# Stack buffers filled once in an earlier stage, and a feed-forward handed on in pieces

## The diff under test

The constant parts are written once, in stage 3: the memsets of VectorE between two of its steps there, those of GpSimd as soon as stage 2 has ended, the mask rows by SyncE behind the stage's weight loads. The buffers of stages 3 and 5 now begin behind the stacks' constant buffers in the arena. The stacks' heads only wait. In the feed-forward the first of an f1 item's two matmuls, and the first of its two gelus, raise semaphores of their own (f1_first, hid_first), so gelu starts on the first half and f2 takes each quarter of the hidden layer as it comes; ScalarE loads the gelu table ahead of its wait for the first matmul.

```diff
     return {"msplit": {"split": 4}, "turn": {"e": 1}, "tail": {"e": 1, "tail": 1}, "pv": {"pv": 1}, "pvt": {"pvt": 1},
             "evac": {"evac": 1}, "sel": {"e": 1}, "inv": {"inv": 1}, "hi": {"hi": 1}, "out": {"s": 1}, "center": {"e": 1, "sq": 1},
             "var": {"e": 1, "rstd": 1}, "apply": {"ln": 1, "scaled": 0 if item[-1] == 3 else 1}, "proj": {"s": 2, "rope": 1}, "vals": {"e": 1},
-            "gain": {"s": 1, "bias": 1}, "biasf": {"bias": 1}, "ktail": {"ktail": 1}, "f1": {"e": 1}, "f2": {"s": 1}}[kind]
+            "gain": {"s": 1, "bias": 1}, "biasf": {"bias": 1}, "ktail": {"ktail": 1}, "f1": {"e": 1, "first": 1}, "f2": {"s": 1}}[kind]
 
 
 COUNTED = ["s", "e", "group", "hi", "c", "q0", "k0", "q1", "k1", "row0", "row1", "chunk", "tail", "ktail", "split", "pv", "pvt",
-           "evac", "inv", "sq", "rstd", "ln", "scaled", "rope", "bias", "n0", "n1", "n2", "self", "cross", "sout", "cout", "ffn"]
+           "evac", "inv", "sq", "rstd", "ln", "scaled", "rope", "first", "bias", "n0", "n1", "n2", "self", "cross", "sout", "cout", "ffn"]
 
 
 class Stretch:
...
         squared, rstd_ready, scaled, ln_applied = (sem(n) for n in ("squared", "rstd_ready", "scaled", "ln_applied"))
         rope_sum, part_hi, part_mid, part_rem, part_lo = (sem(n) for n in (
             "rope_sum", "part_hi", "part_mid", "part_rem", "part_lo"))
+        f1_first, hid_first = sem("f1_first"), sem("hid_first")
         bias_copied = sem("bias_copied")
         max_row = [sem(f"max_row{i}") for i in range(2)]
 
...
                     t = 2 * half + i
                     mm = pe.matmul(e_bank(slot)[:, S * i:S * (i + 1)], w[:, W_F1 + P * t:W_F1 + P * (t + 1)], cols(xn, b),
                                    start=True, stop=True)
+                    if i == 0:
+                        mm.then_inc(f1_first, 1)
                 mm.then_inc(e_full, 1 + z.skipped("e", it))
 
             def f2(it):
                 b = it[1]
                 slot, at = z.use("s", it)
-                pe.wait_ge(e_free, z.after("e", ("f1", b, 1), it))
                 pe.wait_ge(s_free, z.room("s", it, 1))
                 for t in range(FT):
+                    if t % 2 == 0:
+                        pe.wait_ge(hid_first, z.after("first", ("f1", b, t // 2), it))
+                    else:
+                        pe.wait_ge(e_free, z.after("e", ("f1", b, t // 2), it))
                     mm = pe.matmul(s_bank(slot), w[:, W_F2 + P * t:W_F2 + P * (t + 1)], hid[:, t, :], start=(t == 0),
                                    stop=(t == FT - 1))
                 mm.then_inc(s_full, 1 + z.skipped("s", it))
...
             def f1(it):
                 _, b, half = it
                 slot, at = z.use("e", it)
+                if half == 0:
+                    act.preload_act_table_set("gelu_and_others")
                 act.wait_ge(bias_copied, z.ahead("bias", it))
-                act.wait_ge(e_full, at + 1)
                 for i in range(2):
                     t = 2 * half + i
+                    if i == 0:
+                        act.wait_ge(f1_first, z.ahead("first", it) + 1)
+                    else:
+                        act.wait_ge(e_full, at + 1)
                     op = act.activation(hid[:, t, :], e_bank(slot)[:, S * i:S * (i + 1)], ACT.Gelu, bias=bias_f[:, t:t + 1])
-                op.then_inc(e_free, 1 + z.skipped("e", it))
+                    op.then_inc(e_free if i else hid_first, 1 + (z.skipped("e", it) if i else 0))
                 if half == 1:
                     both_log_and_exp(act)
 
...
                     sp.dma_start(wh2[head_rows(r), q, 3 * P:4 * P], head[0:DH2, 3 * DH2:3 * DH2 + P]).then_inc(w_pair2[q], 16)
 
 
-        used[0] = 0
+        used[0] = stack_consts_end
         rw3 = carve(8)
         rb3 = carve(8)
         iota3 = carve(8)
...
                 ve.wait_ge(s3["low"], b + 1)
                 ve.wait_ge(s3["spread_mm"], b + 1)
                 ve.tensor_tensor(cols(masked3, b), bank(6 + b), cols(low3, b), ALU.mult).then_inc(s3["masked"], 1)
+            ve.memset(vaug[:, :, :, :, :], 0.0).then_inc(v_zeroed, 1)
+            ve.memset(vaugc[:, :, :], 0.0).then_inc(v_zeroed, 1)
+            ve.memset(vtail[:, :, :], 0.0).then_inc(v_zeroed, 1)
+            ve.wait_ge(v_zeroed, 3)
+            for i in range(2):
+                ve.memset(vaug.rearrange("p b t (e i j) c -> p (b t e) i j c", i=2, j=4)[:, :, i, :, 16 * i + HD:16 * i + HD + 1],
+                          1.0).then_inc(setup_done, 1)
+                ve.memset(vaugc.rearrange("p b (e i j) c -> p (b e) i j c", i=2, j=4)[:, :, i, :, 16 * i + HD:16 * i + HD + 1],
+                          1.0).then_inc(setup_done, 1)
+            for q in range(4):
+                i, p, rows = q // 2, q % 2, slice(32 * q, 32 * q + 32)
+                ve.memset(vtail.rearrange("p b (e i j) c -> p (b e) i j c", i=2, j=4)
+                          [rows, :, i, 2 * p:2 * p + 2, 16 * i + HD:16 * i + HD + 1], 1.0).then_inc(setup_done, 1)
             for b in range(B):
                 ve.wait_ge(s3["out_mm"], b + 1)
                 ve.scalar_tensor_tensor(cols(x, b), bank(4 + b), vec3[:, 4:5], cols(x, b), ALU.add, ALU.add)\
                   .then_inc(x_ready, 1)
+
+        SETUP = 8
+        rows_made = sem("rows_made")
+
+        def b3_pool(gp, c):
+            x_is(c["x"])(gp, 1)
+            for a in (*qst, *kst, *kstc):
+                gp.memset(a[:, :, :], 1.0).then_inc(rows_made, 1)
+            for a in ktail:
+                gp.memset(a[:, :, :], 0.0).then_inc(rows_made, 1)
 
         def b3_sp(sp, c):
             x_is(c["x"])(sp, 1)
...
                               ("wo3", wo3[:, :, :]), ("spread3", spread3), ("vec3", vec3[:, 0:5])):
                 src = dram[name].rearrange("p (t n) -> p t n", t=FT) if name == "wo3" else dram[name]
                 sp.dma_start(dst[0:8, :] if name == "spread3" else dst, src).then_inc(s3["loaded"], 16)
-
-
-        used[0] = 0
+            sp.wait_ge(mask_made, 3)
+            sp.wait_ge(rows_made, 6)
+            for b in range(B):
+                for r in range(2):
+                    row = 64 * r + ROW_MASK
+                    sp.dma_start(kst[b][row:row + 1, :, :],
+                                 mask_row[b:b + 1, 0:S].unsqueeze(1).broadcast_to([1, IDX, S])).then_inc(const_rows, 16)
+                    sp.dma_start(kstc[b][row:row + 1, :, :],
+                                 mask_row[b:b + 1, S:S + CPAD].unsqueeze(1).broadcast_to([1, IDX, CPAD])).then_inc(const_rows, 16)
+
+
+        used[0] = stack_consts_end
         FI = 3
         WT5 = 2 * FI + FI
         NB5 = WT5 * P // 32
...
 
         def stack_pe(pe, c):
             x_is(c["x"])(pe, 1)
-            pe.wait_ge(setup_done, c["setup"])
+            pe.wait_ge(setup_done, SETUP)
+            pe.wait_ge(rows_made, 8)
             pe.wait_ge(selector_moved, 16)
-            pe.wait_ge(const_rows, 16 * 4 * B * c["stacks"])
+            pe.wait_ge(const_rows, 16 * 4 * B)
             stack_walk(pe, c, lambda z, l: stack_pe_items(pe, z))
 
         def stack_act(act, c):
-            act.wait_ge(setup_done, c["setup"])
+            act.wait_ge(setup_done, SETUP)
             stack_walk(act, c, lambda z, l: stack_act_items(act, z))
 
         def stack_dve(ve, c):
             x_is(c["x"])(ve, 1)
-            ve.memset(vaug[:, :, :, :, :], 0.0).then_inc(v_zeroed, 1)
-            ve.memset(vaugc[:, :, :], 0.0).then_inc(v_zeroed, 1)
-            ve.memset(vtail[:, :, :], 0.0).then_inc(v_zeroed, 1)
-            ve.wait_ge(v_zeroed, 3 * c["stacks"])
-            for i in range(2):
-                ve.memset(vaug.rearrange("p b t (e i j) c -> p (b t e) i j c", i=2, j=4)[:, :, i, :, 16 * i + HD:16 * i + HD + 1],
-                          1.0).then_inc(setup_done, 1)
-                ve.memset(vaugc.rearrange("p b (e i j) c -> p (b e) i j c", i=2, j=4)[:, :, i, :, 16 * i + HD:16 * i + HD + 1],
-                          1.0).then_inc(setup_done, 1)
-            for q in range(4):
-                i, p, rows = q // 2, q % 2, slice(32 * q, 32 * q + 32)
-                ve.memset(vtail.rearrange("p b (e i j) c -> p (b e) i j c", i=2, j=4)
-                          [rows, :, i, 2 * p:2 * p + 2, 16 * i + HD:16 * i + HD + 1], 1.0).then_inc(setup_done, 1)
             ve.wait_ge(bias_ready, 1)
             stack_walk(ve, c, lambda z, l: stack_dve_items(ve, z, l))
             ve.wait_ge(s_free, c["stretches"]["end"]["s"])
...
 
         def stack_pool(gp, c):
             x_is(c["x"])(gp, 1)
-            for a in ktail:
-                gp.memset(a[:, :, :], 0.0).then_inc(setup_done, 1)
-            for a in (*qst, *kst, *kstc):
-                gp.memset(a[:, :, :], 1.0).then_inc(setup_done, 1)
-            if c["stacks"] == 1:
-                gp.wait_ge(loaded, LOADED)
-                for dst, src in ((mask_row[:, 0:S], mask_u8[:, 0:S]), (mask_row[:, S:S + CTX], mask_u8[:, S:S + CTX])):
```

(21 more changed lines are left out.)

## What the kernel has to compute

```python
def _L2_xcond_ref(x, noise_emb, context, src_mask, ctx_mask, ...):
    NL, D, H, DFF = (6, 128, 16, 512)
    ...
    for i in range(NL):
        xn = _adaln(x, noise_emb, n1_w[i], n1_b[i])
        q, k, v = jnp.split(xn @ qkv_w[i].T, 3, axis=-1)
        q = _rope(q.reshape(B, L, H, HD)); k = _rope(k.reshape(B, L, H, HD)); v = v.reshape(B, L, H, HD)
        x = x + _attn(q, k, v, src_mask).reshape(B, L, D) @ so_w[i].T
        xn = _adaln(x, noise_emb, n2_w[i], n2_b[i])
        ...
        x = x + _attn(q, k, v, ctx_mask).reshape(B, L, D) @ co_w[i].T
        xn = _adaln(x, noise_emb, n3_w[i], n3_b[i])
        h = jax.nn.gelu(xn @ f1_w[i].T + f1_b[i], approximate=False)
        x = x + (h @ f2_w[i].T + f2_b[i])
    return x
...
x = x + _L1_xcond_ref(...)   # stage 2
x = x + _L1_ffn_ref(...)     # stage 3
x = x + _L2_xcond_ref(...)   # stage 4, a stack
x = x + _L2_ffn_ref(...)     # stage 5
x = x + _L3_xcond_ref(...)   # stage 6, a stack
x = x + _L3_ffn_ref(...)     # stage 7
```

## Baseline

| | before |
|---|---|
| median of 3 executions | 3810.31 us (3807.06 to 3817.44) |
| profiled execution, its own time | 3800.29 us |
| its span | 3798.5 us |
| mean granted TensorE clock | 0.902 |
| PE busy | 3001.4 us (79%) |
| DVE busy | 2000.6 us (53%) |
| ACT busy | 1909.7 us (50%) |
| POOL busy | 825.8 us (22%) |
| chain that ended last | PE 64%, DVE 16%, ACT 7%, issue 6%, POOL 4% |

### Its profile

The page is one execution under the profiler, slowest core; times in us unless marked ns, Lnnn a source line. Parts: engine busy times, 40 slices in busy tenths (PEclk is TensorE's granted clock), DMA queues, the critical chain, the costliest instruction groups (busy, mean ns, idle before and its releaser), DMA issues.

```text
span 3798.5 us, 49696 instructions
## 1 busy us (share of the span) xinstructions
PE 3001.4 (79%) x15209; PEld 990.3 (26%) x15209; DVE 2000.6 (53%) x3449; ACT 1909.7 (50%) x2691; POOL 825.8 (22%) x1335
## 2 busy tenths in 40 slices
PE   6698999966878788787878732878878787888866
PEld 2243333322222222222222211222222222222225
DVE  3313444316658375655747354847566483756624
ACT  4443333324647466564746520665657475665632
POOL 0001444432212222221222202221222122122211
PEclk9898999977989899898989966998999899999987
DMA  1011000001011110101111000111011111101020
GB/s 39 13 31 29 1 1 1 1 10 40 20 34 40 31 36 25 47 25 33 36 30 43 15 13 19 38 31 35 26 37 28 33 41 33 34 26 46 22 103 17
DMA packets 125685, 110.61 MB, mean 29 GB/s; under 512 B 50078, under 2 KB 116204, under 8 KB 125420
## 3 DMA queue, kind: packets, MB, share of 16 engines
q1 hardware_dynamic: 115052, 97.85, 8.8%
q10 hardware_dynamic: 10368, 9.44, 0.8%
HBM read 41.96 MB, written 0.52 MB: 11 GB/s over the span
## 4 chain that ended last, share of the span: by engine, by line
PE 64%; DVE 16%; ACT 7%; issue 6%; POOL 4%; ACTq 2%; SPq 1%; DMA 0%; DVEq 0%; POOLq 0%
PE ps L507 10%; DVE arena L772 7%; PE ps L452 5%; PE ps L481 4%; PE ps L625 3%; PE ps L615 3%; PE ps L573 3%; PE ps L535 3%; PE ps L1422 3%; ACT arena L650 3%; PE ps L559 2%; PE ps L1438 2%; PE ps L524 2%; PE ps L551 2%; PE ps L515 2%
## 5 line engine op out<-in xcount | busy, mean ns | idle before, releaser
L650 ACT ACTIVATE arena<-ps 128x1024 f32<-128x1024 f32 x960 | 936.5, 1023 | 336.0 <-PE ps L481 332.2
L772 DVE TENSOR_REDUCE arena<-ps 128x1 f32<-128x512 f32 x1536 | 966.3, 683 | 212.0 <-PE ps L452 186.0
L507 PE MATMUL ps<-arena 128*32 128x512 f32 x3840 | 512.7, 608 | 20.5 <-ACT arena L650 18.0
L452 PE MATMUL ps<-arena 49*128 49x512 bf16 x1536 | 320.7, 414 | 238.2 <-DVE arena L772 200.3
L481 PE MATMUL ps<-arena 52*128 52x512 bf16 x1920 | 346.5, 387 | 28.5 <-ACT arena L650 25.3
L774 DVE TENSOR_REDUCE arena<-ps 128x3 f32<-128x462 f32 (+1 forms) x576 | 302.9, 579 | 108.3 <-PE ps L459 104.6
L852 POOL TENSOR_TENSOR arena<-arena,zeros 128x16 bf16<-128x16 f32 x192 | 42.6, 222 | 1075.9 <-DVE arena L772 638.7
L452 PEld LDWEIGHTS ps<-arena 49*128 49x128 bf16 x1536 | 75.4, 94 | 591.4 <-DVE arena L772 496.5
L862 POOL TENSOR_TENSOR arena<-arena 128x512 f32<-128x512 f32 x96 | 122.1, 1272 | 451.2 <-ACT arena L682 451.2
L868 POOL TENSOR_TENSOR arena<-arena 128x512 bf16<-128x512 f32 (+1 forms) x84 | 92.6, 1102 | 528.9 <-ACT arena L709 528.9
L792 DVE SCALAR_TENSOR_TENSOR tmp<-tmp,arena,rstd 128x512 f32<-128x512 f32 x72 | 54.1, 752 | 269.0 <-ACT rstd L699 266.7
(11 more groups left out here) (357 smaller groups left out, 4243.8 us busy)
## 6 DMA issues: line engine op xcount, KB each, us to landing
arena<-arena SPq DMA_DIRECT2D x720, 64.0 KB
arena<-we_dram SPq DMA_DIRECT2D x24, 578.5 KB, 7.6
arena<-arena ACTq DMA_DIRECT2D x144, 64.0 KB
w<-weights_dram SPq DMA_DIRECT2D x26, 320.0 KB, 3.0
w<-weights_dram SPq DMA_DIRECT2D x13, 512.0 KB, 3.9
arena<-arena SPq DMA_DIRECT2D x384, 6.0 KB
arena<-arena SPq DMA_DIRECT2D x288, 19.2 KB
w<-weights_dram SPq DMA_DIRECT2D x39, 128.0 KB, 2.2
```

The source lines that it names most:

```text
L452: pe.matmul(s_bank(slot + r), qst[b][rows, idx, P * qt:P * (qt + 1)], kst[b][rows, idx, :], start=True, stop=True).then_inc(s_full, 1 + (z ...
L507: mm = pe.matmul(bank(7)[32 * j:32 * j + 32, :], v, prob[:, slot, j, :], start=(g % 2 == 0 and kt == 0), stop=(a == 0 and g % 2 == 1 and k ...
L650: act.activation(prob[:, chunk_no(b, a, g, kt) % NPROB, 2 * p:2 * p + 2, :], e_bank(slot).rearrange("p (j n) -> p j n", j=2), ACT.Exp, sca ...
L772: op = ve.tensor_reduce(nmax[:, g % 2, r, n:n + 1], s_bank(slot + r), AX.X, ALU.max, negate=True)
```

## A guess before measuring

The prediction took setup, not arithmetic, to bound the kernel at each stack's head. Its terms, 51.6 + 3 + 3 + 2, about 60 us, led from 3810.31 to 3751 us, range 3738 to 3768.

## On the chip

New time over old: 0.9828, so faster.

| | before | after |
|---|---|---|
| median | 3808.68 us (4 executions) | 3745.48 us (3736.70 to 3748.63, 4 executions) |
| ratio, with its 95% interval | | 0.9828 (0.9803 to 0.9852) |
| span of the profiled execution | 3798.5 us | 3734.9 us |
| mean granted TensorE clock | 0.902 | 0.910 |

The account below looks back on a forecast made before the run.

Parts of the forecast that it names:

- the waits: Heads of the two transformer stacks: setup before the first matmul, 26.5 and 25.1 us, leaves the path, 51.6 us in all.
- the first matmuls: First four matmul records of each stack: they run at the faster rate, about 1.5 us a stack, 3 us in all.
- the stage would hide the work: Stage 3: idle GpSimd (50.72 us) and VectorE (18.33 us) should hide the setup, so 51.6 us leave the path.
- The feed-forward: All 24 second matmul groups: TensorE waited only 3.6 us for gelu, so handing pieces on saves about 3 us.
- buffers that come free sooner: In the layers: an allowance of 2 us for buffers free earlier.
- The strongest way to the other side: In the 12 layers: earlier gelu shifts ScalarE against score and exp work; 5.5 us lost each, about 3822 us; slower 0.02.

## Review

### Why the prediction was right, with two side terms missed

The gain is the waiting at the two stack heads. Before, TensorE waited 26.6 and 25.1 us after x was ready while GpSimd filled buffers for 18.3 us (and, in the first stack, made the mask row for 1.2 us more) and SyncE then issued eight mask rows; after, it waits 0.04 us. With the setup moved alone, the feed-forward left as it was, the kernel took 3744.96 us against 3803.30, the median of 17 executions of the kernel before (ratio 0.9852, interval 0.9828 to 0.9876); with the feed-forward alone it took 3796.43 (0.9985, interval 0.9976 to 0.9995).

- The heads. The prediction took 51.6 us for the waits and 3 us for the first matmuls. From x to the first scaled layer norm the heads fell from 38.43 and 36.85 us to 10.35 each, 54.58 in sum: the two terms together, to a tenth of a us. That each head counts by itself was shown with the setup made once but left at the first head: the first kept 38.28 us, the second alone fell to 10.35, and the kernel took 3776.55 us against 3803.30 (0.9935, interval 0.9912 to 0.9958).

- The clock at the heads. The prediction read the 3 us off matmul rows that were slow just behind the wait. They are the clock, and the windows show it: just behind the wait TensorE is granted 0.50 of full speed, the 1.2 GHz level, and a matmul on x takes 1061 ns; with the wait gone the same matmuls run at the 2.4 GHz level, at 1.00, and take 592 ns. From the first matmul to the scaled layer norm the heads took 11.85 and 11.73 us before and 10.29 after, 3.0 us less in sum. Busy time of the engines in windows of the kernel before, then of the kernel after (window, its length, PE, PEld, DVE, ACT, POOL, granted clock, DMA share, GB/s):

```profile
855.00:859.00 4.00, 4.00 (x5) 1.67 (x6) 0.00 (x0) 1.32 (x3) 0.00 (x0) 0.50 0.00 0
2326.00:2330.00 4.00, 3.65 (x5) 1.48 (x6) 0.00 (x0) 1.08 (x2) 0.00 (x0) 0.50 0.00 0
```

```profile
825.70:828.00 2.30, 1.98 (x4) 0.68 (x4) 0.04 (x1) 0.98 (x3) 0.00 (x0) 1.00 0.00 0
2268.00:2271.00 3.00, 2.19 (x5) 0.68 (x4) 0.69 (x1) 0.79 (x2) 0.00 (x0) 1.00 0.00 0
```

- Stage 3. That the stage would hide the work was nearly right, and its price, which the prediction put at nothing, was the first term missed: the stage grew from 42.35 to 44.01 us, and took 44.0 in each of the three kernels with the setup there, 42.2 and 42.4 in the two others run without it. Nothing on the stage's way waits for the moved work, but for 0.1 us behind one small op of VectorE. TensorE stays longer at the lower clock, at the first matmuls of the hidden layer. Windows of the kernel before and of the kernel after, and of the kernel with the setup once at the first head (columns as above):

```profile
805.05:808.46 3.41, 3.41 (x5) 1.50 (x5) 0.69 (x1) 0.00 (x0) 0.00 (x0) 0.50 0.00 0
808.46:812.00 3.54, 3.54 (x10) 1.52 (x9) 0.00 (x0) 1.37 (x2) 0.00 (x0) 1.00 0.00 0
```

```profile
800.31:807.14 6.83, 6.83 (x9) 2.52 (x8) 5.33 (x4) 0.69 (x1) 0.00 (x0) 0.50 0.02 5
807.14:811.00 3.86, 3.86 (x10) 1.71 (x9) 1.56 (x10) 1.38 (x2) 0.00 (x0) 1.00 0.00 0
```

```profile
803.04:806.45 3.41, 3.41 (x5) 1.24 (x5) 1.04 (x2) 0.00 (x0) 0.00 (x0) 0.50 0.00 0
```

  The stretch at 0.50 is 6.8 us long with the setup in the stage and 3.4 without. At half the clock the 3.4 us more cost 1.7 us of matmul time, and the stage grew by 1.66. It is not where stage 2 left the clock: in the third of these kernels the clock rises to 1.00 and falls again at the same distance from the end of stage 2 as in the kernel after (15.1 and 18.6 us, against 15.2 and 18.6), and still the low stretch is 3.4 us. So the longer stretch comes with the moved setup, in three kernels of three. What in that setup keeps the clock low is not shown: TensorE is busy throughout the low stretch with it and without.

- The feed-forward. Forecast 3 us, by the 3.6 us that TensorE had waited for gelu in all; measured 4.10: from the scaled layer norm to the last add, the last feed-forward of each stack took 12.99 and 13.21 us before and 11.05 in both stacks after. TensorE had waited for gelu in these two places only; in the 22 others f2 stood far enough behind f1 in the order that gelu was done. The medians of four executions are too coarse for this, with 3744.96 us for the setup alone and 3745.48 for both changes; it is read from the stretch, and from the 3796.43 us of the feed-forward alone. In the groups by line after, the wait for gelu is gone from f2:

```profile
L631 PE MATMUL ps<-arena,w 128*128 128x512 f32 x192 | 118.0, 772 | 4.4 <-DVE arena L785 3.4 <-DVE arena L783 0.5
```

  The pieces are enough for all of it. Taking the early table load away again left that stretch at 11.05 and 11.04 us, in one execution: the load of 1.28 us then comes behind the first f1 matmul, and by the third gelu nothing is left of the delay. The Trainium skill, ScalarE: Activation LUTs, section What ACT_TABLE_LOAD costs, puts a load at about 1283 ns and a switch at about 2.66 us with its drain. The trace agrees on the load (1283 ns in the groups), not on the drain, and the measurement decides: without the early load the first gelu began 0.01 us behind the load, and in the kernel before the load that follows the gelus began 0.02 us behind them. Counted from the start of the op that makes the input of f1, the first gelu came 1.46 us later than with the table already there.

- The layers. The 2 us allowed for buffers that come free sooner were the second term missed: with the feed-forward alone changed the layers kept their length within 0.2 us per stack (1325.68 and 1325.72 against 1325.51 and 1325.61). That the whole change shows 2.04 us less there is no evidence for it, as the first stack's layers took as little with the setup alone moved (1324.27 us, against 1324.09 with both), and that kernel's second stack took 4.1 us more than its first. The strongest way to the other side, that earlier gelu gets into the way of the score work, didn't come about: the layers kept their length. Its price was added up wrongly, too: 5.5 us in each of 12 layers are 66 us, which on 3751 gives 3817; 3822 comes out only if the 3 and 2 us of the feed-forward fall away as well.

The touched stretches sum to 54.58 + 4.10 - 1.66 = 57.0 us, where the terms of the prediction sum to 59.6: the 2 us for buffers didn't come, stage 3 took 1.7, and the feed-forward gave 1.1 more. The medians differ by 63.2, and the interval of the ratio, 56.4 to 75.0 us, holds both. Of the profiled pair's 63.6 us, 4.86 are stage 2, which the change doesn't touch, and 2.04 the layers. So the total lies near the 60 forecast partly by luck. Against the median of the 17 other executions of the kernel before the change gives 57.8 us, near the sum of the stretches.

### What to carry to other kernels

A wait at the head of a stage, in which the engine that sets the time has nothing to do, is worth its full length (here 51.6 us), and a little more (3.0), since the matmuls behind it start at the lower clock; read it as the time from the stage's input being ready to the first instruction of the bound engine. Constant parts of a buffer can be written in any earlier stage that leaves the engines idle, if the memory is not carved for something else in between, at the price of an offset in the arena and, here, of 1.7 us in that stage. Splitting a handover pays only where the consumer waits in the trace: here 2 of 24 places, about 2 us each.

### What the hardware showed that was not expected

A small VectorE op waited for a GpSimd memset. The cast of eight columns in stage 3, in the timeline before, and after with the memset that runs beside it:

```profile
800.01 0.17 DVE L1756 CAST arena<-arena 128x8 f32<-128x8 uint32 x1
```

```profile
795.60 1.17 POOL L1800 MEMSET arena<- 128x1280 bf16 x1
795.99 0.80 DVE L1767 CAST arena<-arena 128x8 f32<-128x8 uint32 x1
```

The memset ends at 796.77 and the cast at 796.79. In all three kernels with the setup in stage 3 the cast takes 0.80 to 0.81 us and ends 0.02 to 0.03 us behind the memset beside it; in the three others it takes 0.17. It costs about 0.1 us here: TensorE goes from one group of matmuls to the one behind the cast in 3.53 us, against 3.43 in the kernel with the setup once at the first head. The Trainium skill, GPSIMD Engine Reference, section Specifications, has GpSimd's SBUF interfaces shared with VectorE, in contention with VectorE instructions in a two-port mode or with two SBUF inputs. The trace agrees that there is contention; whether the cast ran in a two-port mode no run shows, and the comparison right behind it, which has two SBUF inputs, kept its time beside the next memset (0.23 us, against 0.22 before), so there the measurement decides.

An untouched stage can differ by nearly 5 us between kernels. Stage 2 took 469.30 us in the kernel before and in the one with the feed-forward alone, and 464.3 to 464.5 us in the four others, one of which differs from the kernel before only from stage 4 on. The granted clock goes with it. Windows of the kernel before, then after, in the stage's first part:

```profile
320.00:480.00 160.00, 147.25 (x629) 51.99 (x628) 65.34 (x125) 47.40 (x62) 58.01 (x43) 0.95 0.06 13
```

```profile
320.00:480.00 160.00, 146.25 (x636) 50.50 (x634) 66.67 (x127) 47.73 (x62) 59.53 (x44) 0.97 0.06 13
```

The 4.9 us lie within what separates executions of one kernel here (3794 to 3812 us for the kernel before). What makes the clock differ in this stage was not looked for. Terms of a few us are therefore read from the stretch that the change touches, not from the total.
